# Third attention with the value projection behind the second scores and the query transposes ahead of them; sixth stage with four load slots and statistics three batches ahead

### What is the reference?

```python
x = x + jnp.tanh(g_xattn[0]) * _L0_xattn_ref(_layernorm(x, axis=-1), ctx_2048, ...)
x = x + jnp.tanh(g_ffn[0]) * _L0_ffn_ref(_layernorm(x, axis=-1), ...)
x = x + jnp.tanh(g_xattn[1]) * _L1_xattn_ref(_layernorm(x, axis=-1), ctx_2048, ctx_2048, L1_xattn_gamma)
x = x + jnp.tanh(g_ffn[1]) * _L1_ffn_ref(_layernorm(x, axis=-1), ...)
x = x + jnp.tanh(g_xattn[2]) * _L2_xattn_ref(_layernorm(x, axis=-1), ctx_2048, mask_BxSxS2_ff0, ...)
x = x + jnp.tanh(g_ffn[2]) * _L2_ffn_ref(_layernorm(x, axis=-1), L2_ffn_factors, L2_ffn_bias)
x = x + jnp.tanh(g_xattn[3]) * _L3_xattn_ref(_layernorm(x, axis=-1), ctx_2048, ctx_2048)
x = x + jnp.tanh(g_ffn[3]) * _L3_ffn_ref(_layernorm(x, axis=-1), ...)
return x

def _L2_xattn_ref(x, cond, mask, wq, bq, wk, bk, wv, bv, wo, bo):   # the third attention
    q = _w8a8_linear(x, wq, bq).reshape(B, N, H, D).transpose(0, 2, 1, 3)
    k = (cond @ wk.T + bk).reshape(B, L, H, D).transpose(0, 2, 1, 3)
    v = (cond @ wv.T + bv).reshape(B, L, H, D).transpose(0, 2, 1, 3)
    scores = jnp.einsum('bhnd,bhld->bhnl', q, k) * inv_sqrt_d + mask[:, None]
    attn = jax.nn.softmax(scores, axis=-1)
    o = jnp.einsum('bhnl,bhld->bhnd', attn, v)
    o = o.transpose(0, 2, 1, 3).reshape(B, N, C)
    return _w8a8_linear(o, wo, bo)

def _L3_xattn_ref(Q, K, V):                                         # "sixth stage" (f[6], s6_*)
    dk = Q.shape[1]
    x = jnp.einsum('bdn,bdm->bnm', Q, K) / sqrt(dk)
    score = jax.nn.sigmoid(x)
    return jnp.einsum('bvn,bnm->bvm', V, score)
```

### Which lines change?

In stage 4 the projection of keys and values is split: the values of batch b+1 are projected at the head of the turn of b, where the query transposes of b were, and the query transposes of b+1 go just ahead of the second scores of b; ScalarE's copy of the transposed queries moves with them. In stage 6 the weights and the plain context rows get four slots each (two further ones of each lie in space that is free by then), filled before the stage; ctxT keeps two. The statistics of a batch are taken one turn earlier than its normalisation, and the loops of SyncE, VectorE, ScalarE and TensorE are written out.

```diff
--- before.py
+++ after.py
@@ -157,6 +157,7 @@
         eb_n = sb("eb_n", [128, 16])
         eb_r = sb("eb_r", [128, 16])
         eb_p = sb("eb_p", [128, 3, 16], BF16)
+        ebias_at = here()
         ebias = sb("ebias", [96, TOP_E * C], BF16)
         ones96 = sb("ones96", [96, 128], BF16)
         sbias = sb("sbias", [128, TOP_E])
@@ -255,7 +256,11 @@
         hTf = over(rden_at, "hTf", [128, 4, 2 * T])
         parts_at = here()
         W7C = W7 // NB
-        w7_raw = over(parts_at, "w7_raw", [128, 2, W7C])
+        w7_raw01 = over(parts_at, "w7_raw", [128, 2, W7C])
+        w7_raw2 = over(ebias_at, "w7_raw2", [128, W7C])
+        cnat_more = over(cparts_at, "cnat_more", [128, 2, C])
+        ctx_rows = [cnat[:, 0], cnat[:, 1], cnat_more[:, 0], cnat_more[:, 1]]
+        w7_raw = [w7_raw01[:, 0], w7_raw01[:, 1], w7_raw2[:], PT[:, 4096:4096 + W7C]]
 
         with nc.sbuf_tensor("q_parts", [128, 2, H0, R0], BF16) as q_parts:
             kop01 = q_parts[:].rearrange("p s h r -> p (s h r)")[0:120].rearrange("p (s h n) -> p s h n", s=2, h=8)
@@ -417,7 +422,7 @@
                              ("mxT_psum", 1, 0), ("mxT", 1, 0), ("st", 1, 0), ("p", 2, 2), ("pv", 1, 0), ("pvc", 1, 0), ("pvT", 1, 0), ("rden", 1, 0), ("on", 1, 0),
                              ("oquant", 6, 0), ("oT_psum", 1, 0), ("oT", 1, 0), ("y", 1, 0), ("fin", 2, 0)])
         ff_flags(5)
-        stage_flags(6, LN + [("w7_raw0", 16, 0), ("w7_raw1", 16, 0), ("w7_high", 1, 0), ("w7_low", 1, 0), ("ctx_loaded0", 16, 0), ("ctx_loaded1", 16, 0), ("rows_loaded0", 16, 0), ("rows_loaded1", 16, 0), ("s_psum", 1, 0), ("s", 1, 0), ("y", 1, 0)])
+        stage_flags(6, LN + [("w7_raw0", 16, 0), ("w7_raw1", 16, 0), ("msk_loaded0", 16, 0), ("msk_loaded1", 16, 0), ("q_stored0", 16, 0), ("q_stored1", 16, 0), ("w7_high", 1, 0), ("w7_low", 1, 0), ("ctx_loaded0", 16, 0), ("ctx_loaded1", 16, 0), ("rows_loaded0", 16, 0), ("rows_loaded1", 16, 0), ("s_psum", 1, 0), ("s", 1, 0), ("y", 1, 0)])
         ff_flags(7)
         stage_flags(8, [(n, 1, 0) for n in tile_flags7], N_TILES)
 
@@ -2614,9 +2619,9 @@
             def first():
                 copy_x(0)
                 copy_k(0, 0)
+                copy_q(0, 0)
 
             def body(pp, p, b, n, m, s, turn):
-                copy_q(b, s)
                 if pp is not None:
                     copy_o(pp)
                 if p is not None:
@@ -2625,6 +2630,8 @@
                     copy_x(n)
                     copy_k(n, 1 - s)
                 copy_maxima(b)
+                if n is not None:
+                    copy_q(n, 1 - s)
                 wait("st", b, 1)
                 for k in range(2):
                     A.activation(PT[:, 1024 * k:1024 * (k + 1)], bank(4 + 2 * k, 2), ACT.Exp).then_inc(F("p").sem, 1)
@@ -2649,10 +2656,12 @@
                     t = nc.tensor.transpose(bank(0).bitcast(BF16)[:, 128 * c:128 * (c + 1)], qx[:, 128 * c:128 * (c + 1)], identb[:])
                 t.then_inc(F("xT_psum").sem, 1)
 
-            def project_context(b, s, turn):
+            def project_values(b, s, turn):
                 wait(f"ctx_loaded{s}", turn, 16)
                 for c in range(2):
                     MM(bank(1)[:, C:2 * C], ctxT[:, s, c], wvT[:, c], start=(c == 0), stop=(c == 1))
+
+            def project_keys(s):
                 for g in range(2):
                     for c in range(2):
                         t = MM(bank(2)[:, 128 * g:128 * (g + 1)], wkT[:, c, g], ctxT[:, s, c], start=(c == 0), stop=(c == 1))
@@ -2710,11 +2719,14 @@
 
             def first():
                 transpose_x(0)
-                project_context(0, 0, 0)
+                project_values(0, 0, 0)
+                project_keys(0)
                 project(0)
+                transpose_q(0)
 
             def body(pp, p, b, n, m, s, turn):
-                transpose_q(b)
+                if n is not None:
+                    project_values(n, 1 - s, turn + s)
                 wait("msk", b, 2)
                 wait("p", b, -1)
                 add_mask(s, 0, 0)
@@ -2734,7 +2746,7 @@
                     values(p, 1 - s)
                 if n is not None:
                     transpose_x(n)
-                    project_context(n, 1 - s, turn + s)
+                    project_keys(1 - s)
                     project(n)
                 for k in range(2):
                     wait("mx", b, k + 1)
@@ -2748,6 +2760,8 @@
                 for r in range(4):
                     for g in range(4):
                         MM(bank(4 + r)[:, 128 * g:128 * (g + 1)], sel4[:, 4 * r + g], mxq4[:], start=False, stop=False, skip_group_check=True)
+                if n is not None:
+                    transpose_q(n)
                 for g in range(4):
                     for r in range(4):
                         t = MM(bank(4 + r)[:, 128 * g:128 * (g + 1)], kT4[32 * r:32 * r + 32, s, g // 2], qT4[32 * r:32 * r + 32, s, g], start=False, stop=True, skip_group_check=True)
@@ -2764,96 +2778,109 @@
             turns(pe, first, body, last)
 
 
+        RAW_SLOTS = ("w7_raw0", "w7_raw1", "msk_loaded0", "msk_loaded1")
+
+        ROW_SLOTS = ("rows_loaded0", "rows_loaded1", "q_stored0", "q_stored1")
+
+        def rows_in(b):
+            return f[6, ROW_SLOTS[b % 4]]
+
+        def raw_in(b):
+            return f[6, RAW_SLOTS[b % 4]]
+
         def s6_sp(sp):
             F = lambda n: f[6, n]
 
-            def load(b, s):
-                sp.dma_start(ctxT[:, s], a["ctxT"][:, b]).then_inc(F(f"ctx_loaded{s}").sem, 16)
-
-            def load_rows(b, s):
-                sp.dma_start(cnat[:, s], a["ctx"][:, b]).then_inc(F(f"rows_loaded{s}").sem, 16)
-
-            def load_w(b, s):
-                sp.dma_start(w7_raw[:, s], a["w7"][:, bass.ds(b * W7C, W7C)]).then_inc(F(f"w7_raw{s}").sem, 16)
+            def load(b):
+                sp.dma_start(ctxT[:, b % 2], a["ctxT"][:, b]).then_inc(F(f"ctx_loaded{b % 2}").sem, 16)
+
+            def load_rows(b):
+                sp.dma_start(ctx_rows[b % 4], a["ctx"][:, b]).then_inc(rows_in(b).sem, 16)
+
+            def load_w(b):
+                sp.dma_start(w7_raw[b % 4], a["w7"][:, b * W7C:(b + 1) * W7C]).then_inc(raw_in(b).sem, 16)
             for b in range(2):
-                load(b, b)
-                load_rows(b, b)
-                load_w(b, b)
+                load(b)
+                load_rows(b)
+                load_w(b)
+            sp.wait_ge(fsum_ready, 8)
+            for b in range(2, 4):
+                load_rows(b)
+                load_w(b)
             stage_over(sp, 6)
-            with sp.Fori(0, NB // 2 - 1) as i:
-                for u in range(2):
-                    sp.wait_ge(F("s_psum").sem, F("s_psum").at(i * 2 + u, 1))
-                    load_rows(i * 2 + (u + 2), u)
-                    sp.wait_ge(F("w7_low").sem, F("w7_low").at(i * 2 + u, 1))
-                    load_w(i * 2 + (u + 2), u)
-                    sp.wait_ge(F("y").sem, F("y").at(i * 2 + u, 1))
-                    load(i * 2 + (u + 2), u)
+            for b in range(NB - 2):
+                if b < NB - 4:
+                    sp.wait_ge(F("s_psum").sem, F("s_psum").at(b, 1))
+                    load_rows(b + 4)
+                    sp.wait_ge(F("w7_low").sem, F("w7_low").at(b, 1))
+                    load_w(b + 4)
+                sp.wait_ge(F("y").sem, F("y").at(b, 1))
+                load(b + 2)
 
         sgm = PT[:, 5120:6144].rearrange("p (s n m) -> p s n m", s=2, n=2)
 
         def s6_dve(dve):
             F = lambda n: f[6, n]
 
-            def norm(b, s):
-                ln_stats(6, dve, b, None, s)
-                ln_apply(6, dve, b, s, xn[:, s, 0])
-
-            def first():
-                norm(0, 0)
-                norm(1, 1)
-
-            def body(p, b, n, s, turn, turn_b):
-                if n is not None:
+            def apply(b):
+                ln_apply(6, dve, b, b % 2, xn[:, b % 2, 0])
+
+            for b in range(2):
+                ln_stats(6, dve, b, None, b)
+            apply(0)
+            ln_stats(6, dve, 2, None, 0)
+            apply(1)
+            for b in range(NB):
+                if b < NB - 2:
                     dve.wait_ge(F("s_psum").sem, F("s_psum").at(b, 1))
-                    norm(n, s)
-                if n_stages > 7 and isinstance(b, int) and b == NB - 2:
+                    apply(b + 2)
+                if b < NB - 3:
+                    ln_stats(6, dve, b + 3, None, (b + 3) % 2)
+                if n_stages > 7 and b == NB - 2:
                     pair_apply(dve, 0)
+                w = slice(b * W7C, (b + 1) * W7C)
                 dve.wait_ge(F("w7_high").sem, F("w7_high").at(b, 1))
-                nc.vector.tensor_tensor(w7l[:, bass.ds(b * W7C, W7C)], w7_raw[:, s], w7h[:, bass.ds(b * W7C, W7C)].bitcast(F32), ALU.subtract).then_inc(F("w7_low").sem, 1)
+                nc.vector.tensor_tensor(w7l[:, w], w7_raw[b % 4], w7h[:, w].bitcast(F32), ALU.subtract).then_inc(F("w7_low").sem, 1)
```

(40 more changed lines are left out.)

### What does the profiler show before the change?

The page is one execution under the profiler, slowest core; times in us unless marked ns, Lnnn a source line. Parts: engine busy times, 40 slices in busy tenths (PEclk is TensorE's granted clock), DMA queues, the critical chain, the costliest instruction groups (busy, mean ns, idle before and its releaser), DMA issues.

```text
span 1303.5 us, 32812 instructions
## 1 busy us (share of the span) xinstructions
PE 1064.0 (82%) x11717; PEld 826.4 (63%) x11717; DVE 840.9 (65%) x2315; ACT 545.8 (42%) x1065; POOL 530.7 (41%) x1053
## 2 busy tenths in 40 slices
PE   4898898994686488887888799999946569978898
PEld 2576676773576244444666577777734459977798
DVE  2565675765454689985666567777656666655475
ACT  2454465554454377664000023333311554346532
POOL 2454554654884888721101112222152224520261
PEclk8898898998798599998999899999968999989999
DMA  5321323411565554441000000000010530134331
GB/s 181 130 83 71 131 92 131 161 41 42 169 208 165 141 145 142 136 120 65 1 1 0 16 26 25 16 24 21 4 41 0 165 117 33 66 103 151 117 113 63
DMA packets 105787, 112.66 MB, mean 86 GB/s; under 512 B 12548, under 2 KB 95636, under 8 KB 104892
## 3 DMA queue, kind: packets, MB, share of 16 engines
q1 hardware_dynamic: 96732, 88.47, 21.6%
q0 software_dynamic: 8064, 22.06, 5.5%
q10 hardware_dynamic: 864, 0.43, 0.1%
HBM read 66.07 MB, written 44.84 MB: 85 GB/s over the span
## 4 chain that ended last, share of the span: by engine, by line
PE 58%; DVE 14%; issue 9%; ACT 7%; DMA 6%; POOL 5%; SPq 1%; DVEq 1%; ACTq 0%; POOLq 0%
PE psum L2677 5%; DMA PT<-xs 4%; PE psum L1082 3%; DVE mx L852 2%; PE psum L2392 2%; ACT PT L2335 2%; PE psum L1014 2%; ACT ext L2344 2%; POOL rstd L757 2%; PE psum L1065 2%; PE psum L1681 2%; PE psum L1016 2%; PE psum L1045 2%; PE psum L2377 2%; PE psum L1683 2%
## 5 line engine op out<-in xcount | busy, mean ns | idle before, releaser
L755 POOL TENSOR_SCALAR veps<-mv 128x1 f32<-128x1 f32 x112 | 27.2, 243 | 314.8 <-DVE mv L742 179.3
L852 DVE TENSOR_REDUCE mx<-psum 128x6 f32<-128x960 f32 (+3 forms) x80 | 80.7, 1009 | 68.7 <-PE psum L1050 67.4
L733 POOL DMA_INDIRECT got<-ys,rows_y x64 | 64.1, 1001 | 115.6 <-DMA ys<-yt 93.3
L939 ACT ACTIVATE PT<-psum 128x1024 f32<-128x1024 f32 x64 | 65.5, 1024 | 70.2 <-PE psum L1070 70.2
L2295 DVE TENSOR_REDUCE mx<-psum 128x4 f32<-128x1024 f32 x64 | 77.0, 1206 | 19.9 <-PE psum L2366 19.1
L2335 ACT ACTIVATE PT<-psum 128x1024 f32<-128x1024 f32 x64 | 65.5, 1023 | 34.6 <-PE psum L2377 34.3
L2677 PE MATMUL psum<-mskp,ident_r 128*128 128x512 f32 x256 | 71.3, 415 | 9.0 <-ACT PT L2630 8.6
L2106 DVE SCALAR_TENSOR_TENSOR x<-psum,cw,x 128x256 f32 (+1 forms) x128 | 53.0, 476 | 36.2 <-PE psum L2054 36.0
L1681 PE MATMUL psum<-xnTh,w7h 128*128 128x256 f32 x256 | 74.4, 291 | 1.2 <-issue 0.7
L1683 PE MATMUL psum<-xnTh,w7l 128*128 128x256 f32 x256 | 72.4, 283 | 0.0
L1682 PE MATMUL psum<-xnTl,w7h 128*128 128x256 f32 x256 | 72.4, 283 | 0.0
(11 more groups left out here) (414 smaller groups left out, 3425.2 us busy)
## 6 DMA issues: line engine op xcount, KB each, us to landing
xs<-qpad SPq DMA_DIRECT2D x17, 1024.0 KB, 5.1
PT<-xs SPq DMA_DIRECT2D x78, 128.0 KB, 2.1
ys<-yt SPq DMA_DIRECT2D x78, 128.0 KB, 2.1
ctxT<-in_ctxT SPq DMA_DIRECT2D x48, 128.0 KB, 2.3
ext<-qscr SPq DMA_DIRECT2D x96, 64.0 KB, 2.5
w_raw<-in_w SPq DMA_DIRECT2D x16, 384.0 KB, 3.3
arena<-in_w SPq DMA_DIRECT2D x4, 1280.0 KB, 10.1
q_parts<-kscr SPq DMA_DIRECT2D x66, 64.0 KB, 2.2
```

Of the source, the lines that this page charges most:

```text
L733: pool.indirect_dma_start(out=dst[:, t % 4, k], out_offset=None, in_=ys[:], in_offset=bass.IndirectOffsetOnAxis(ap=rows_y[:, t, k:k + 1], ...
L852: V.tensor_reduce(mx0[:, u0:u0 + m].rearrange("p j e -> p e j"), src, axis=AX.X, op=ALU.max, negate=True).then_inc(F("mx").sem, 1)
L939: A.activation(PT[:, 1024 * r:1024 * (r + 1)], bank(6, 2), ACT.Exp).then_inc(F("p").sem, 1)
```

### How long did it take before?

| what | value |
|---|---|
| median of 3 runs | 1305.46 us (1303.05 to 1307.54) |
| the profiled execution | 1305.35 us, span 1303.5 us |
| busy: PE, PEld | 1064.0 us (82%), 826.4 us (63%) |
| busy: DVE, ACT, POOL | 840.9 us (65%), 545.8 us (42%), 530.7 us (41%) |
| mean granted TensorE clock | 0.936 |
| stage 6, first statistics to last update of x | 1006.55 to 1065.40 us |

### What was expected?

TensorE was taken to bound the third attention, a VectorE-GpSimd loop the sixth stage; 4.5 + 12.1 = 16.6 us saved, 1305.5 to 1288.9 us. Predicted 1289 us, 8 times in 10 between 1283 and 1298.

### Faster or slower?

The edit saved 1.3% of the run time.

| what | before | after |
|---|---|---|
| median | 1304.26 us (1300.03 to 1307.54) | 1287.7 us (1283.12 to 1293.26) |
| ratio after / before | | 0.987, 95% interval 0.9838 to 0.9903 |
| profiled execution's span | 1303.5 us | 1291.4 us |
| ends of turn to turn, third attention | 12.64 us | 12.22 us |
| period of the sixth stage | 3.43 us | 2.76 us |

The changed kernel is 1.3% faster, about 17 us by the ratio (12.7 to 21.1 us). The two profiled executions lie only 12.1 us apart. Cut at the same events, their spans differ like this; the first and the last row hold no code that the change touches.

What follows compares the result with a forecast made beforehand.

Steps and rivals of the forecast that it cites:

- The sum: Whole kernel: 4.5 us from the third attention and 12.1 us from the sixth stage, 16.6 us saved.
- the mechanism: Third attention: value projection (0.92 us) fits the 1.03 us exponential gap; transposes go onto the chain; query copy delays nothing.
- the term: Third attention: net about 0.3 us a batch, 15 times, 4.5 us saved.
- That step: Sixth stage: subtraction and x update fill the 1.27 us wait for GpSimd's power; aggregation costs 0.2 us, giving 2.36 us.
- the right price of the transfers: Sixth stage: ctxT, two slots behind the weights, raises the likely period from 2.36 to 2.6 us.
- The sixth stage's term: Sixth stage: 14 times 0.83 us is 11.6 us, plus about 0.5 us from an earlier start, 12.1 us.
- the rest of the stage: Sixth stage, outside the period: its earlier start gives about 0.5 us more.

### Why was the prediction right, and which step of it missed?

**The sum held.** The forecast was 16.6 us less; the timed runs give a ratio of 0.987, 17.0 us, with 12.7 to 21.1 us as its interval. With the third attention's part alone in the kernel before, the ratio was 0.9969 (0.995 to 0.9989), with the sixth stage's part alone 0.9921 (0.9895 to 0.9947); their product is 0.989, inside the interval of the whole. The main cause of the gain is the sixth stage: it took 58.9 us before and 48.5 us after, because its period, the time from one batch to the next, fell from 3.43 to 2.76 us. Before, VectorE waited 1.08 us for GpSimd's reciprocal root in a turn, and with the statistics a turn earlier 0.45 us. This is read from the traces: the earlier statistics and the four load slots were always run together, so how much the slots were needed for it is not shown.

**Third attention: the mechanism held, the term was a little small.** The forecast took 0.92 us of value projection off TensorE's chain and put 0.6 us of transposes on it, 4.5 us in all. On the chain the transposes cost 0.44 us (their record is still 0.60 us long, but 0.17 us of it lies beside the matmuls ahead of them; the forecast took nearly the whole record of 0.66 us as the cost), the key projection grew from 0.89 to 0.95 us, and the turn went from 12.64 to 12.22 us. That is -0.92 + 0.44 + 0.06 = -0.42 us, where -0.3 us was forecast. Fourteen turns give 5.9 us, and the two ends of the stage give 1.0 us back, which the forecast did not count: 4.9 us. The stage took 232.4 and 232.6 us in two executions with the old order and from 227.4 to 227.8 us in six with the new one. The value projection fits in the time of the exponential (from 835.67 to 836.80 us, the next masks start at 836.88), and the query copy of 0.58 us lies under the second scores of 1.17 us, both as forecast.

**Sixth stage: the period was forecast at 2.6 us, was 2.76 us, and for another reason.** The forecast put 2.36 us on VectorE's work and raised it to 2.6 us for transfers, since ctxT has only two slots behind the weights, and it took GpSimd's steps to be hidden. That step failed. With no reload of ctxT at all, the period stayed at 2.76 us (40.7 us from the first to the last update of x, as in the changed kernel and as with the sixth stage's part alone). What set it was GpSimd: the change moved VectorE's subtraction, which reads w7_raw and w7h from SBUF for 0.93 us, to the very time at which GpSimd takes its first step of the reciprocal root (veps, an addition on one number a partition), and this step went from 0.22 to 0.73 us. The loop is then statistics to aggregation 0.57, aggregation to veps 0.38, veps 0.73 and 0.08 to the power, power 0.57 and 0.11 to the normalisation, normalisation to statistics 0.33: together 2.77 us. With the subtraction's second input in PSUM, at the same length and the same place, veps took 0.21 us again. With the statistics four batches ahead veps was held as long (0.72 us), but the normalisation no longer waited for GpSimd and the stage took 39.6 us: the held step costs time only through this loop.

The Trainium skill's page "SBUF — State Buffer", under "Who interferes with whom", has this as a rule: a VectorE instruction with two inputs in SBUF contends with a GpSimd instruction that reads SBUF, and the one that comes second waits for the whole of the other. The trace agrees: veps starts 0.28 us behind the start of the subtraction and ends 0.08 us behind its end. The same page says that VectorE with at most one SBUF input, outside its two-port modes, does not contend; the power step of 0.57 us beside the update of x, which has one of its two tensor inputs in PSUM, and veps at 0.21 us beside the subtraction with an input in PSUM both agree.

**Transfers were a real bound, one place further back.** With GpSimd's step free the stage took 39.3 us in place of 40.7 us, with the statistics four batches ahead 39.6 us, one execution each, both at about 2.6 us a turn with x waiting for matmuls that wait for ctxT. Only with the held step and the ctxT loads both gone did the turn fall to 2.25 us, 34.6 us for the stage (these lengths go from the first to the last update of x). So 2.6 us was the right price of the transfers, there was a dearer bound in front of it, and VectorE's own work was 2.25 us, not 2.36 us. The sixth stage's term came to 10.4 us where 12.1 us was forecast: 14 turns of 0.67 us are 9.4 us in place of 11.6 us, and the rest of the stage gave 1.0 us in place of 0.5 us. That the period came out only 0.16 us from the forecast was luck, since nothing in the forecast priced the held step.

**What hid the misses.** The two misses partly cancelled. The third attention gave 0.4 us more than forecast, the sixth stage 1.7 us less; together 15.3 us by the traces, well within what the timed runs can tell from 16.6 us. The profiled executions themselves lie only 12.1 us apart, since TensorE's granted clock fell to 0.54 to 0.60 for some 7 us behind the sixth stage in the one of the changed kernel (3.1 us), and 2.9 us more were lost behind the first update of x in the seventh stage, in code that is the same; the sixth stage's part alone had the same stretch at full clock and 32.4 us. That last stretch took from 205.7 to 209.3 us in the executions of the five kernels that leave nothing out; why is left open. The old sixth stage took 58.9 and 61.6 us in two executions and the new one 48.5 and 49.5 us in two, so its gain of 10.4 us is known from the traces to some 3 us; the timed runs of its part alone give 10.3 us (6.9 to 13.7 us).

### What carries over to other kernels?

Before an operation of VectorE with two inputs in SBUF is moved into the time in which a loop waits for GpSimd, add its remaining length to GpSimd's step: here a step of 0.22 us became 0.73 us and held the turn at 2.76 us; with the step free the turn took 2.62 us on the mean, and with the transfers of ctxT out as well 2.25 us. When a wait vanishes in the trace but the period stays, as TensorE's wait for ctxT did here, look for the loop in the chain of waits, not for the longest wait. Two bounds that lie within some per cent of each other (2.76 and 2.6 us here) are only seen by taking out both: one alone gave nothing, the other 1.4 us, both 6.1 us.

### What did the runs show of the hardware?

- The length of a GpSimd operation on one number a partition, 0.22 us, rose to 0.72 to 0.73 us in the sixth stage whenever it started 0.28 us into a VectorE subtraction of 0.93 us with both inputs in SBUF, and stayed at 0.21 us with one of them in PSUM. That subtraction is as long either way (0.92 us), so VectorE itself pays nothing for the second input's place.
- The transfers reached 241 GB/s at a DMA share of 0.84, and 259 GB/s at 0.88 with the subtraction's input in PSUM, against 194 GB/s at 0.65 before. Divided by its share, each of these comes to an estimate of 287 to 298 GB/s at full share.
- The same pause of TensorE behind the sixth stage (1.5 us busy in 4 us) was followed by a granted clock of 1.00 in the kernel before and in the sixth stage's part alone, and by 0.60 and 0.54 in the changed kernel, where the stretch took 3.1 us longer.
